# Preparing weights ahead of a graph loop: centring on ACT, maxima on raw weights, and the first graph's layer norm moved forward

**Profiler page.** How to read it: one execution, slowest core, us unless ns; L and a number is a source line. 1 busy time by engine, 2 the same in 40 slices (tenths; PEclk the granted TensorE clock), 3 DMA queues, 4 the chain that set the end, 5 groups by cost and what they waited for, 6 DMA issues and landing times.

```text
span 2789.6 us, 96458 instructions
## 1 busy us (share of the span) xinstructions
PE 2667.2 (96%) x29696; PEld 1830.8 (66%) x29696; DVE 2348.0 (84%) x10196; ACT 2083.4 (75%) x7819; POOL 1151.8 (41%) x1555
## 2 busy tenths in 40 slices
PE   0899999999999999999999999999999999999994
PEld 0466666666666666666666667666666666666663
DVE  7588888888888888888888888888888888888884
ACT  1377787777777777777777778777777777787774
POOL 0144444444444444444444444444444444444442
PEclk9999999999999999999999999999999999999996
DMA  3256445545455455454555544544555545545544
GB/s 109 44 105 118 107 108 117 108 110 111 108 115 109 108 117 110 109 113 108 114 108 108 117 108 108 117 108 110 111 108 114 109 108 117 110 108 115 108 107 73
DMA packets 917091, 301.35 MB, mean 108 GB/s; under 512 B 830518, under 2 KB 917052, under 8 KB 917052
## 3 DMA queue, kind: packets, MB, share of 16 engines
q1 hardware_dynamic: 916332, 300.87, 49.6%
q10 hardware_dynamic: 720, 0.01, 0.0%
HBM read 74.21 MB, written 25.17 MB: 36 GB/s over the span
## 4 chain that ended last, share of the span: by engine, by line
PE 93%; DVE 3%; DMA 1%; issue 1%; SPq 1%; POOL 0%; ACT 0%; DVEq 0%; POOLq 0%; ACTq 0%
PE bank L1130 26%; PE bank L1131 25%; PE bank L1132 25%; PE bank L1171 12%; PE bank L1197 3%; PE bank L1147 2%; PE bank L1160 1%; PE bank L1164 0%; DMA pT<-prob_hl 0%; DMA hT<-h_split 0%; DVE bounds L713 0%; SPq L372 0%; DVE wd_raw L1046 0%; DVE wd_lo L723 0%; DVE w_sum L1044 0%
## 5 line engine op out<-in xcount | busy, mean ns | idle before, releaser
L1130 PE MATMUL bank<-wd_hi,hT 128*128 128x384 f16 x2304 | 755.0, 328 | 3.9 <-DMA hT<-h_split 3.9
L1131 PE MATMUL bank<-wd_lo,hT 128*128 128x384 f16 x2304 | 753.7, 327 | 0.0
L1132 PE MATMUL bank<-wd_hi,hT 128*128 128x384 f16 x2304 | 753.4, 327 | 0.0
L494 POOL TENSOR_TENSOR prob_hl<-prob,prob_hl 128x384 f16<-128x384 f32 x512 | 500.9, 979 | 242.9 <-ACT prob_hl L627 235.1
L584 ACT ACTIVATE prob<-score_neg,shifted_top 128x128 f32<-128x128 f32 x1536 | 499.1, 392 | 5.2 <-DVE shifted_top L838 5.2
L466 POOL TENSOR_TENSOR rstd<-var,half_neg 128x1 f32<-128x1 f32 x512 | 283.1, 553 | 497.2 <-DVE var L739 271.8
L594 ACT ACTIVATE score_junk<-score_neg 128x128 f32<-128x128 f32 x1536 | 452.5, 301 | 0.0
L898 DVE CUSTOM_DVE_ANT_0 score_neg<-bank,adj_s,scl 128x128 f32<-128x128 f32 x1536 | 438.5, 347 | 1.4 <-issue 1.3
L555 ACT ACTIVATE h_split<-h_nat 128x384 f16<-128x384 f32 x384 | 198.3, 516 | 296.0 <-DVE h_nat L747 292.6
L1130 PE MATMUL bank<-hT,wm_hi 128*128 128x128 f16 x2304 | 394.1, 220 | 2.5 <-DMA hT<-h_split 2.5
L1132 PE MATMUL bank<-hT,wm_lo 128*128 128x128 f16 x2304 | 394.2, 220 | 0.0
(11 more groups left out here) (156 smaller groups left out, 7013.5 us busy)
## 6 DMA issues: line engine op xcount, KB each, us to landing
x_in<-in_x SPq DMA_DIRECT2D x128, 192.0 KB, 2.7
x_res<-in_x SPq DMA_DIRECT2D x128, 192.0 KB, 2.4
out<-out_sb SPq DMA_DIRECT2D x128, 192.0 KB, 1.9
adj_in<-in_adj SPq DMA_DIRECT2D x128, 64.0 KB, 2.2
adj_late<-in_adj SPq DMA_DIRECT2D x128, 64.0 KB, 2.0
pT<-prob_hl SPq DMA_TRANSPOSE x512, 2.8
hT<-h_split SPq DMA_TRANSPOSE x384, 2.7
wd_raw<-in_w_digcn SPq DMA_DIRECT2D x6, 576.0 KB, 8.4
```

What stands on the lines that cost most here:

```text
L494: pool.tensor_tensor(prob_hl[:, r, 1], prob[:, r], prob_hl[:, r, 0], ALU.subtract).then_inc(prob_lo_made[r], 1)
L1130: pe.matmul(out_ap, a_hi, b_hi, start=first, stop=False)
L1131: pe.matmul(out_ap, a_hi, b_lo, start=False, stop=False)
L1132: return pe.matmul(out_ap, a_lo, b_hi, start=False, stop=last)
```

**Starting point.**

| | us |
|---|---|
| median of 3 runs | 2794.02 (2791.47 to 2796.77) |
| the profiled execution | 2791.28, span 2789.6 |
| PE busy over the span | 2667.2 (96%) |
| PE busy in 300 to 2700 us | 2400.00 of 2400.00 |
| PE busy in 0 to 60 us; in 60 to 120 us | 0.00; 38.18 |
| DVE busy in 0 to 60 us; ACT in the same | 49.69; 12.85 |

**Computes.**

```python
# block 1: two layers of graph convolution, each
u = h @ h.T / temper
a = softmax(u)
delta = a * adj
attn = delta / (delta.sum(-1) + 1e-10)
ctx = (attn * upper) @ (h @ wl.T + b_l) + diag(attn) * (h @ ws.T + b_s) + (attn * lower) @ (h @ wr.T + b_r)
h = relu((ctx - mean(ctx)) / sqrt(var(ctx) + 1e-12) * g + beta)
# block 2: attention with 12 heads and adj as bias on the scores
q, k, v = x @ Wq.T, x @ Wk.T, x @ Wv.T + bv
o = softmax(q @ k.T * SCALE + adj) @ v
out = o @ Wo.T + bo
# the whole
h = relu(layernorm(x)); x = x + block1(h, adj)
h = relu(layernorm(x)); x = x + block2(h, adj)
```

**Change tried.**

- ACT, not DVE, centres the six weights: for each, three copies of 128x384 with a running sum, a small scaling to the negative mean, and three additions of that mean in place. It waits for DVE's maximum of the same weight, as it overwrites what DVE reads.
- DVE takes the maxima of the raw weights; for block 1 the maximum is doubled when the scale is made (a centred value is at most twice the raw maximum).
- The four head weights signal one shared semaphore, and DVE's maxima of them wait for all four.
- Sums, variance and normalisation of graph 0 move ahead of and between DVE's first maxima; its high half comes on ACT behind the centring, its low half on DVE after `prepared`, and SyncE's turn of graph 0 ahead of the bias rows' DMA.
- On DVE the low halves of the six weights of block 1 come after constants and biases; those of the four heads come at the end of DVE's first step.
- ACT's ten high halves now wait for the scales and for its own centring.

The loop's own code is the same but for tests that hold for graph 0 alone. `centre_weight` on ACT is new; the diff:

```diff
@@ -222,7 +222,7 @@
         n_weights = 3 * L + 4
         n_small = 2 * L + 2
         spread_in, bias_bounds_made, bias_bounds_shared = sem("spread_in"), sem("bias_bounds_made"), sem("bias_bounds_shared")
-        weight_in, small_in = [sem(f"weight_in{n}") for n in range(n_weights)], sem("small_in")
+        weight_in, heads_in, small_in = [sem(f"weight_in{n}") for n in range(3 * L)], sem("heads_in"), sem("small_in")
         x_loaded = [sem("x_loaded0"), sem("x_loaded1")]
         adj_loaded = [sem("adj_loaded0"), sem("adj_loaded1")]
         x_res_loaded = [sem("x_res_loaded0"), sem("x_res_loaded1")]
@@ -232,6 +232,7 @@
         bias_zeroed, bias_in, bias_split, bias_ready = sem("bias_zeroed"), sem("bias_in"), sem("bias_split"), sem("bias_ready")
         consts_made, bounds_made, bounds_shared = sem("consts_made"), sem("bounds_made"), sem("bounds_shared")
         scale_step, scales_made, prepared = sem("scale_step"), sem("scales_made"), sem("prepared")
+        w_centre_step = sem("w_centre_step")
         w_split_hi, w_split_lo = sem("w_split_hi"), sem("w_split_lo")
 
         u_done = [sem(f"u_done{l}") for l in range(L)]
@@ -392,7 +393,7 @@
                                  w_digcn[l, w].rearrange("(c p) e -> p c e", p=128)).then_inc(weight_in[3 * l + w], 16)
             for w in range(4):
                 sp.dma_start(wm_raw[:, w, :, :],
-                             w_mha[w].rearrange("(c p) e -> p c e", p=128)).then_inc(weight_in[3 * L + w], 16)
+                             w_mha[w].rearrange("(c p) e -> p c e", p=128)).then_inc(heads_in, 16)
 
 
             small = [(lnw[:, l, :], ln_w[l]) for l in range(L)] + [(lnb[:, l, :], ln_b[l]) for l in range(L)]
@@ -422,7 +423,8 @@
                 if g3.exists():
                     turn_h(2, v_done, g3)
                 if t.exists():
-                    turn_h(0, val_done[0][SELF], t)
+                    if not t.first():
+                        turn_h(0, val_done[0][SELF], t)
                 if g5.exists():
                     turn_o(g5)
                 if g3.exists():
@@ -432,6 +434,7 @@
                 if g5.exists():
                     store(g5)
 
+            turn_h(0, val_done[0][SELF], Graph(0, 0, B - 1))
             sp.wait_ge(bias_split, 1)
             for w in range(3):
                 sp.dma_start(bias_hi[32 * w + 1:32 * w + 2, :, :], bias_lo[32 * w:32 * w + 1, :, :]).then_inc(bias_ready, 16)
@@ -511,7 +514,8 @@
                 if g5.exists():
                     probs_lo(3, g5)
                 if t.exists():
-                    rstd_of(0, t, ln0_step[2])
+                    if not t.first():
+                        rstd_of(0, t, ln0_step[2])
                 if g3.exists():
                     rstd_of(3, g3, res_step[3])
                 if t.exists():
@@ -526,10 +530,10 @@
                     probs_lo(1, g4)
                     probs_lo(2, g4)
 
+            rstd_of(0, Graph(0, 0, B - 1), ln0_step[2])
             pool.wait_ge(bias_bounds_made, len(spread))
             pool.partition_all_reduce(bias_max[:, :], bias_part[:, :], 128,
                                       bass.bass_isa.ReduceOp.max).then_inc(bias_bounds_shared, 1)
-
             pool.wait_ge(bounds_made, n_weights)
             pool.partition_all_reduce(bound_all[:, :], bounds[:, :], 128,
                                       bass.bass_isa.ReduceOp.max).then_inc(bounds_shared, 1)
@@ -542,6 +546,21 @@
 
             for tile, src in zip(spread_tiles, spread):
                 act.dma_start(tile[:, :], src.rearrange("(p k) -> p k", p=128)).then_inc(spread_in, 16)
+            def centre_weight(n):
+
+                raw = weight(wd_raw, wm_raw, n)
+                act.wait_ge(weight_in[n], 16)
+                for c in range(C):
+                    ins = act.activation(score_junk[:, c].rearrange("p c n -> p (c n)"), raw[:, c, :], ACT.Copy, accum_out=w_sum[:, n, c:c + 1])
+                ins.then_inc(w_centre_step, 1)
+                act.wait_ge(w_centre_step, 3 * n + 1)
+                act.activation(w_mean_neg[:, n, :], w_sum[:, n, :], ACT.Copy, scale=-1.0 / D).then_inc(w_centre_step, 1)
+                act.wait_ge(w_centre_step, 3 * n + 2)
+                act.wait_ge(bounds_made, n + 1)
+                for c in range(C):
+                    ins = act.activation(raw[:, c, :], raw[:, c, :], ACT.Identity, bias=w_mean_neg[:, n, c:c + 1])
+                ins.then_inc(w_centre_step, 1)
+
             def split_high(n):
 
                 act.activation(weight(wd_hi, wm_hi, n), weight(wd_raw, wm_raw, n), ACT.Copy,
@@ -643,7 +662,8 @@
                 if g2.exists():
                     self_copy(1, g2)
                 if t.exists():
-                    h_hi_of(0, ln0_step[3], t)
+                    if not t.first():
+                        h_hi_of(0, ln0_step[3], t)
                 if g1.exists():
                     side_values(0, 1, g1)
                 if g4.exists():
@@ -692,7 +712,11 @@
                 if g4.exists():
                     score_sums(3, g4)
 
+            for n in range(3 * L):
+                centre_weight(n)
+            h_hi_of(0, ln0_step[3], Graph(0, 0, B - 1))
             act.wait_ge(scales_made, 1)
+            act.wait_ge(w_centre_step, 9 * L)
             for n in range(n_weights):
                 split_high(n)
             act.wait_ge(prepared, 1)
@@ -947,21 +971,25 @@
                 if g4.exists():
                     v_biased(g4)
                 if t.exists():
-                    input_sums(t)
-                    mean_var_of(0, ln0_step[0], ln0_step[1], t)
+                    if not t.first():
+                        input_sums(t)
+                    if not t.first():
+                        mean_var_of(0, ln0_step[0], ln0_step[1], t)
                 if g3.exists():
                     residual(g3)
                 if g4.exists():
                     shift_top(2, g4)
                 if t.exists():
-                    outer_var(0, ln0_step[1], ln0_step[2], t)
+                    if not t.first():
+                        outer_var(0, ln0_step[1], ln0_step[2], t)
                 if g5.exists():
                     pad_kept(g5)
                 if g3.exists():
                     residual_sums(g3)
                     mean_var_of(3, res_step[1], res_step[2], g3)
                 if t.exists():
-                    normalise(x_in[:, t.parity, :], 0, 0, ln0_step[3], t)
+                    if not t.first():
+                        normalise(x_in[:, t.parity, :], 0, 0, ln0_step[3], t)
                 if g3.exists():
                     outer_var(3, res_step[2], res_step[3], g3)
                 if g4.exists():
@@ -973,7 +1001,8 @@
                 if g3.exists():
                     normalise(x1[:, :], 3, 2, res_step[4], g3)
                 if t.exists():
-                    h_lo_of(0, t)
+                    if not t.first():
+                        h_lo_of(0, t)
                 if g2.exists():
                     soft_max_scaled(g2)
                 if g3.exists():
@@ -1037,23 +1066,25 @@
                     head_scores(0, g3)
                     head_scores(2, g3)
                     head_scores(1, g3)
-
-            def centre_weight(n):
-
-                raw = weight(wd_raw, wm_raw, n)
-                own(dve.tensor_reduce(w_sum[:, n, :], raw, X_AXIS, ALU.add))
-                own(dve.tensor_scalar(w_mean_neg[:, n, :], w_sum[:, n, :], -1.0 / D, None, ALU.mult))
-                own(dve.tensor_tensor(raw, raw, w_mean_neg[:, n, :].unsqueeze(2).broadcast_to([128, C, D]), ALU.add))
+                if t.first():
+                    for n in range(3 * L, n_weights):
+                        split_low(n)
 
             def weight_max(n):
 
-                dve.wait_ge(weight_in[n], 16)
                 if n < 3 * L:
-                    centre_weight(n)
+                    dve.wait_ge(weight_in[n], 16)
+                else:
+                    dve.wait_ge(heads_in, 16 * 4)
                 absmax(bounds[:, n:n + 1], weight(wd_raw, wm_raw, n).rearrange("p c e -> p (c e)")).then_inc(bounds_made, 1)
 
+            g0 = Graph(0, 0, B - 1)
+            input_sums(g0)
+            mean_var_of(0, ln0_step[0], ln0_step[1], g0)
+            outer_var(0, ln0_step[1], ln0_step[2], g0)
             for n in range(3):
                 weight_max(n)
+            normalise(x_in[:, 0, :], 0, 0, ln0_step[3], g0)
 
             dve.wait_ge(spread_in, 16 * len(spread))
             for n, tile in enumerate(spread_tiles):
@@ -1081,9 +1112,10 @@
             for n in range(5, n_weights):
                 weight_max(n)
             dve.wait_ge(bounds_shared, 1)
-            dve.tensor_reduce(need[:, 0:L], bound_all[:, 0:3 * L].rearrange("p (l w) -> p l w", l=L), X_AXIS, ALU.max)
+            own(dve.tensor_reduce(need[:, 0:L], bound_all[:, 0:3 * L].rearrange("p (l w) -> p l w", l=L), X_AXIS, ALU.max))
             own(dve.tensor_copy(need[:, L:L + 4], bound_all[:, 3 * L:n_weights]))
```

(9 more changed lines are left out.)

**Predicted.** The prediction took DVE's nearly gapless work from 7.4 us to step 1 at 71.98 us as the bound that counts; step 1 19.7 and first context up to 21.4 us earlier gave 2794.0 - 20.5 = 2773.5 us, range 2768 to 2781.

**Outcome.** Run time went down by 0.8%.

The changed kernel takes 2771.70 us (median, 2769.34 to 2773.40) against 2793.47 us for the one before (2791.47 to 2796.77, four runs of each): 21.8 us less, ratio 0.992, 95% interval 0.9903 to 0.9938. Forecast were 2773.5 us, 2768 to 2781.

What follows compares the result with a forecast made beforehand.

Steps and rivals of the forecast that it cites:

- Only the stretch before the loop counts: Whole kernel: PE is never idle in the loop and its work stays, so only time ahead of it can be gained.
- Four maxima behind the last load are the new bound: DVE before the loop: last head weight lands about 22 us, four maxima end near 28, scales at 30 instead of 42.2.
- The six additions that left DVE: DVE's centring before the loop: six additions, 8.1 us, leave DVE, part of 17 us removed there.
- ACT's centring ends beside the scales: ACT before the loop: centring takes some 3.7 us per weight, six from 7.4 to about 30 us, when the scales come.
- the summed copy: ACT's centring before the loop: three copies with a running sum per weight, about 0.65 us each.
- The additions, put at 0.5 us: ACT's centring before the loop: three additions of the mean per weight, 0.5 us each.
- The way to no gain that the prediction named: ACT's small summed passes cost twice the estimate: centring ends near 52, high halves near 65, time about 2795 us.
- The head halves stand in front of step 1 wherever they are put: DVE ahead of its step 1: the four head weights' low halves, 5.3 us, still come before it.
- Step 1 at 52.3 us, 19.7 earlier: DVE's step 1 begins at about 52.3 us instead of 71.98, 19.7 us earlier.
- The first context up to 21.4 us earlier: Graph 0's first context: PE's values are already there, so it comes up to 21.4 us earlier.
- The sum, 20.5 us: Whole kernel: 2794.0 less 20.5 us gives 2773.5 us.

**Why the prediction was right, and where its steps missed.**

**The main cause.** The changed kernel is 21.8 us faster (2771.7 against 2793.5) because DVE, which ran almost without a gap from the first weight to the loop, lost two things from its chain: the centring of the weights, and the waits of the first graph's layer norm. The yardstick here is the start of DVE's step 1 (its second pass through the pipeline's step, in which it makes graph 0's side masks and first `ctx`), 71.98 us before and 49.69 changed. With DVE centring the weights again, and all else as changed, the kernel took 2784.6 us, and the scales came at 41.92 us instead of 28.12. With the centring alone moved to ACT in the kernel before, it took 2781.4 us against 2792.8, and step 1 began 13.7 us earlier. So moving the centring to ACT gives 13.8 us at the start of step 1. With the first graph's layer norm put back into the first step the kernel took 2779.8 us, and step 1 began at 57.71 us instead of 49.69: 8.0 us, of which 0.7 was a later start, so 7.3 for the latency of layer norm, turn and first scores. About 1 us more is that DVE makes constants while ACT writes its first high half: in the kernel before, and in that with the centring alone moved, the low halves stand ahead of the constants, and DVE sat 0.91 us waiting for that high half. 13.8 + 7.3 + 1.0 is 22.1, and step 1 began 22.3 us earlier.

**Only the stretch before the loop counts: held.** From the eighth store of a graph's result to the 120th both kernels take 2319.14 us.

**Four maxima behind the last load are the new bound: held, and sized too large.** The prediction had the load at 22, the maxima done at 28 and the scales at 30. It was 21.3, 26.5 and 28.3. The load came 0.6 us sooner than its rows gave (10.8 + 11.1 = 21.9), and four maxima of 1.34 behind 22 end at 27.4, not 28. What the step took as given is that all four maxima stand behind the last load. They do so because the change lets the four head weights share a semaphore: three of them had landed by about 16.6, 18.1 and 19.7 us, and DVE was idle from 18.58 to 21.33. With a semaphore for each, the four maxima could begin at 18.58 and, at 5.1 us for the four, end near 23.7 instead of 26.5. That is an estimate from these times; no run tried it, and ACT's centring, which ends at 27.5, would then be the later of the two things that its high halves wait for.

The six additions that left DVE were priced from the trace, 8.1 us, and took 1358 ns each. The page "VectorE: DVE Perf Modes" of the Trainium skill (the errata section) gives (N + 151) / 0.96 ns for a float32 addition of two tensors, from which an estimate of 1357 ns follows at 1152 elements; this trace agrees.

**ACT's centring ends beside the scales: held, with one term mis-sized.** Forecast were 3.7 us a weight and an end near 30; it was 3.41 a weight (additions of successive weights begin at 8.93 and 12.35) and 27.5. The term that missed was the summed copy, an estimate of 0.65 us: it lasts 508 ns and the read of its sum 0.19 us, but both overlap with their neighbours, so the next copy starts 0.51 us after it. The additions, put at 0.5 us, last 604 ns each but three take 1.62. The Trainium skill, "ScalarE: Activation LUTs", in its section on what a table load costs, has 186 ns + 0.833 ns per element with immediate scale and bias, 280 + 0.833 with a bias read per partition, and an overlap of about 93 ns back to back; an estimate from it at 384 elements is 506 and 600 ns, and this trace agrees with 508 and 604. ACT was done 0.8 us before the scales and so didn't bound anything. The way to no gain that the prediction named, summed passes at twice their price, did not come. It was also added up wrong: three summed copies at 1.3 us instead of 0.65 would lengthen six weights by 11.7 us and end the centring near 42 us, not near 52; for 52 all of ACT's 3.7 us a weight would have to double.

**The head halves stand in front of step 1 wherever they are put: held.** With all ten low halves ahead of the loop the kernel took 2771.75 us, against 2771.70, and step 1 began at 49.75 against 49.69. That part of the change does nothing for the time.

**Step 1 at 52.3 us, 19.7 earlier: the direction held, the size did not.** It began at 49.69, 22.3 earlier. The missing 2.6 us are 1.7 us of the scales' moment and 0.9 us of what follows: from the scales to step 1 it took 21.4 us, where 22.3 were forecast.

**The first context up to 21.4 us earlier: it came 22.4 us earlier, but not by the way that was forecast.** The forecast added up to 1.7 us to the 19.7 of step 1, as PE's values would be there already. They were: PE had its node values 6 us before DVE had the side masks. Yet the first context gained 0.1 us more than step 1 and not 1.7. PE's granted clock fell in that pause, and the four matmuls of the first weighted sum took 2.94 us at 0.50 where they had taken 1.46 at 1.00 in the kernel before, in which PE had no pause there. With 36 filling matmuls, which cut the pause from 5.84 to 1.41 us, they took 1.57 us at 1.00, and the first context came 1.5 us sooner behind step 1 than in the kernel before. The page "TensorE: Matmul & The Clock Gate" of the Trainium skill (Part 1) says that the half clock is the state of rest and that activity releases it, and these two runs agree. The time did not follow, though: it was 2772.5 us with the fillers. In its profiled execution the next turn of `h` took 4.66 us instead of 2.79, which used up the gain; why is not shown.

**The sum, 20.5 us: 21.8 by the medians.** 20.5 lies in the middle of 19.7 and 21.4, so it took over half of a gain at the first context that did not come, on top of a gain at step 1 that was 2.6 us too small. That the two misses have opposite signs is luck, and it brings the sum nearer to the measured time than its terms were. How the head start reaches the end also moves from execution to execution. In the profiled one, 22.4 us at the first context had become 20.7 at the eighth store and 18.3 at the end. A second profiled execution of the same program had 22.6 us at the first context, 23.7 at the eighth store and 23.5 at the end. About 1 us of the difference goes with PE's clock, which was higher within the second graph's node values (0.75 against 0.57 over 64 to 70 us); the cause of the rest is not shown. So one execution's trace fixes the time up to step 1 to 0.2 us here, and that of the whole only to about 5 (spans of 2771.3 and 2766.1 us).

**What to carry to other kernels.**

Where a loop is bound by one engine in all its length, a serial preparation ahead of it is worth about its full length (22.3 us at step 1 here, 21.8 by the medians), and is shortened like any chain: give passes to the engine that is idle (ACT was busy for 12.85 of the first 60 us), up to where the loads become the bound, let each pass wait for its own load only (not tried here, but DVE sat idle for 2.75 us with two of four weights in place), and pull the first item's latency chain under work that must be done anyway. Reordering work that stands ahead of the same point either way gives nothing. To judge parts worth under 3 us here, read fixed moments ahead of the loop in the trace rather than the time of a whole execution.

**What the runs showed of the hardware.**

- Two executions of the same program agree to 0.2 us up to DVE's step 1 (49.69 and 49.50), then part by 3.0 us until the eighth store, keep that distance for 112 graphs (2319.14 and 2319.13 us), and part by 2.2 more in the last eight, while the pipeline empties. PE's clock differs between them in the first steps (0.57 and 0.75 over 64 to 70 us), which goes with about 1 us of the 3.0.
- Matmuls of 384 columns started 0.32 us apart from 41.3 to 45.2 us in the changed kernel and 0.16 apart from then on, while the granted clock stands at 1.00 in both windows. In the kernel before, the slow pace was over after the first five, and in the run with the fillers, the same program up to there, at 41.9 us. The window of 42 to 44 us of the changed kernel, PE busy throughout with 8 matmuls:

```profile
42.00:44.00 2.00, 2.00 (x8) 0.99 (x7) 2.00 (x2) 0.00 (x0) 0.00 (x0) 1.00 0.00 0
```

  So a granted clock of 1.00 ahead of its first fall is not to be read as full pace; the distance between matmuls is. Behind that fall column and pace agree where they were compared: 0.57 over 64 to 70 us, with starts 0.32 us apart up to 69.1 and 0.16 from 69.3 on.
- ACT's copies with a running sum start 0.51 us apart at 384 elements. A copy lasts 0.51 us and the read of its sum 0.19; the read begins 0.41 to 0.43 us into the copy and the next copy 0.09 to 0.10 behind the read's start. As the additions, which have no read, overlap each other by about 0.10 us (three of 604 ns take 1.62), the read costs about 0.1 us, not its 0.19.
